# A bound on the bytes of loads under way: adj @ x with residual and layer norm on 8 cores

### What is the reference?

```python
# x: 8192x128, adj: 8192x8192, h: 8192x128, all float32
y = 0.9 * (adj @ x) + 0.1 * h
z = x + y
out = (z - mean(z)) / sqrt(var(z) + 1e-5)      # over the 128 columns
```

### What does the change do?

For each load a table gives the latest of the loads ahead of it that must have landed before it is issued, so that the loads not known to have landed, with the new one, hold at most 6912 columns (3.4 MB) up to piece 18 and at most 4096 columns (2 MB) from piece 19 on. SP waits for that load's semaphore, which counts 16, one from each DMA engine. The load of h is not counted. The wait for the ring stays.

```diff
+def limit_at(i):
+    return 6912 if i < X_TO else 4096
+
+def size_of(load):
+    what, n = load
+    if what == "own":
+        return OWN_SIZES[n] * F
+    return LATE_SIZES[n] * F if what == "late" else columns(n)
+
+ALL_LOADS = LOADS + [("direct", n) for n in range(len(DIRECTS))]
+ALL_SIZES = [size_of(load) for load in LOADS] + [blocks * P for _, _, blocks in DIRECTS]
+
+def landed_before(at):
+    what, n = ALL_LOADS[at]
+    limit = limit_at(len(PIECES) if what == "direct" else max(m for w, m in ALL_LOADS[:at + 1] if w == "adj") if at else 0)
+    on_their_way = ALL_SIZES[at]
+    for before in range(at - 1, -1, -1):
+        on_their_way += ALL_SIZES[before]
+        if on_their_way > limit:
+            return ALL_LOADS[before]
+    return None
+
+LANDED_BEFORE = {ALL_LOADS[at]: landed_before(at) for at in range(len(ALL_LOADS))}
...
                 if load in RAW_NEEDS and RAW_NEEDS[load]:
                     sp.wait_ge(rest_ready, RAW_NEEDS[load])
+                if LANDED_BEFORE[load]:
+                    sp.wait_ge(landed[LANDED_BEFORE[load]], 16)
...
             for n, (_, _, blocks) in enumerate(DIRECTS):
+                before = LANDED_BEFORE["direct", n]
+                if before and before[0] != "direct":
+                    sp.wait_ge(landed[before], 16)
                 source = adj[DIRECT_ENDS[n] - P * P * blocks:DIRECT_ENDS[n]].rearrange("(p w) -> p w", p=P)
                 sp.dma_start(direct[n][:, :], source).then_inc(direct_landed[n], 16)
```

### Where does the old version spend its time?

One profiled execution on the slowest core, in us unless ns is written; L12 is line 12 of the kernel. 1 busy time (PEld: TensorE's weight loads), 2 busy tenths in 40 slices (PEclk: granted clock), 3 DMA queues, 4 the chain that ended last, 5 costly groups with the idle time before them and its releaser, 6 DMA issues.

```text
span 133.4 us, 1357 instructions; the slowest of 8 cores (131.5 to 133.4 us)
## 1 busy us (share of the span) xinstructions
PE 104.6 (78%) x488; PEld 84.1 (63%) x488; DVE 89.8 (67%) x90; ACT 75.8 (57%) x69; POOL 1.1 (1%) x9
## 2 busy tenths in 40 slices
PE   0058679579375999898849878999999899979860
PEld 0035558367154788575537656888887699969860
DVE  0233638377165999496947488958976678988862
ACT  4162555480629485666465747395757657788321
POOL 3000000000000000000000000000000000000000
PEclk9999999977997799999986999999999999999999
DMA  3999999999999999999999999999999999993011
GB/s 88 166 318 253 305 349 346 339 330 346 301 365 335 324 328 326 343 325 327 348 348 323 317 349 351 316 315 348 337 333 334 319 306 326 342 319 133 3 44 39
DMA packets 8790, 38.88 MB, mean 292 GB/s; under 512 B 976, under 2 KB 1744, under 8 KB 6608
## 3 DMA queue, kind: packets, MB, share of 16 engines
q1 hardware_dynamic: 8784, 38.80, 89.6%
HBM read 38.27 MB, written 0.52 MB: 291 GB/s over the span
## 4 chain that ended last, share of the span: by engine, by line
DMA 54%; PE 17%; ACT 12%; DVE 9%; issue 4%; SPq 2%; DVEq 0%; ACTq 0%
DMA raw<-adj 54%; PE acc L483 15%; ACT head L335 11%; DVE rest L428 6%; SPq L257 2%; PE rows L534 1%; ACT normed L310 1%; DVE stats L365 1%; DVE rstd L399 0%; DVE std L394 0%; DVE ratio L389 0%; DVE mean_var L370 0%; ACT normed L345 0%; PE tail L483 0%; DVE centered L446 0%
## 5 line engine op out<-in xcount | busy, mean ns | idle before, releaser
L428 DVE TENSOR_TENSOR rest<-raw,head 128x1024 fp32r<-128x1024 f32 (+4 forms) x48 | 77.4, 1634 | 34.3 <-ACT head L335 27.0
L335 ACT CAST head<-raw 128x1024 fp32r<-128x1024 f32 (+4 forms) x48 | 65.4, 1380 | 44.3 <-DMA raw<-adj 30.4
L483 PE MATMUL acc<-head 128*128 128x512 f32 x56 | 18.0, 449 | 12.2 <-ACT head L335 12.2
L483 PEld LDWEIGHTS acc<-head 128*128 128x128 f32 x56 | 10.8, 205 | 17.5 <-ACT head L335 15.8
L483 PE MATMUL acc<-head,rest 128*128 128x512 f32 x56 | 18.8, 420 | 0.0
L483 PE MATMUL acc<-rest,head 128*128 128x512 f32 x56 | 18.2, 408 | 0.0
L483 PE MATMUL acc<-head,own_head 128*128 128x512 f32 x16 | 7.3, 545 | 10.6 <-ACT head L335 10.6
L483 PE MATMUL tail<-head,late_head 128*128 128x256 f32 x52 | 13.7, 295 | 1.2 <-ACT head L335 1.1
L483 PEld LDWEIGHTS acc<-head,rest 128*128 128x128 f32 x56 | 11.7, 209 | 2.7
L483 PE MATMUL tail<-head,late_rest 128*128 128x256 f32 x52 | 13.1, 283 | 0.0
L483 PEld LDWEIGHTS acc<-rest,head 128*128 128x128 f32 x56 | 11.3, 201 | 2.6
(11 more groups left out here) (55 smaller groups left out, 56.1 us busy)
## 6 DMA issues: line engine op xcount, KB each, us to landing
raw<-adj SPq DMA_DIRECT2D x14, 1152.0 KB, 19.3
raw<-adj SPq DMA_DIRECT2D x28, 512.0 KB, 19.3
raw<-adj SPq DMA_DIRECT2D x3, 1024.0 KB, 14.1
raw<-x_late SPq DMA_DIRECT2D x3, 512.0 KB, 18.2
own<-x_own SPq DMA_DIRECT2D x2, 256.0 KB, 7.4
residual<-h SPq DMA_DIRECT2D x1, 512.0 KB, 23.4
last_x<-x_late SPq DMA_DIRECT2D x1, 256.0 KB, 21.5
raw<-adj SPq DMA_DIRECT2D x1, 256.0 KB, 18.4
```

Of the source, the lines that this page charges most:

```text
L335: nc.scalar.copy(head_of(load), raw_of(load)).then_inc(head_ready, 1)
L428: nc.vector.tensor_tensor(rest_of(load), raw_of(load), head_of(load).bitcast(fp32), ALU.subtract).then_inc(rest_ready, 1)
L483: last = nc.tensor.matmul(bank, x_part(i, first + j), ring[:, at + cols.start:at + cols.stop], start=opens, stop=closes and ends)
```

### What were the times without the change?

| | before |
|---|---|
| median of 3 runs (lowest to highest) | 135.32 us (134.74 to 136.97) |
| the profiled execution's own time | 135.15 us |
| its span on the slowest core | 133.4 us |
| spans of the 8 cores | 131.5 to 133.4 us |
| mean granted TensorE clock of the cores, share of full speed | 0.949 to 0.974 |
| PE, DVE, ACT busy | 78%, 67%, 57% of the span |
| HBM read | 38.27 MB |
| SP waiting for VectorE to free the ring | 73.0 us in 28 waits |

### What was expected?

The prediction took the kernel to be bound by its loads. From 135.3 us it took 1.0 for a smaller engine spread and added 0.3 for idling of fast engines: about 134.6 us, range 132.6 to 136.8.

### What happened to the run time?

Slower: a run takes 4.3% more time than it did.

| | before | after |
|---|---|---|
| median (lowest to highest), 4 runs each | 135.18 us (134.74 to 136.97) | 140.66 us (140.31 to 141.98) |
| ratio, 95% interval | | 1.043 (1.034 to 1.053) |
| the profiled execution's own time | 135.15 us | 140.94 us |
| its spans by core | 131.5 to 133.4 us | 133.1 to 139.2 us |

The account below looks back on a forecast made before the run.

Parts of the forecast that it names:

- the bounded queue never runs short: Load queue under the new limits: 2.3 MB, then 1.5 MB, still queued when the oldest load has landed.
- 2.3 us from issue to landing: Time of a 128 KB store into an idle queue, taken to show a new load arrives before the lagging engine empties.
- The lagging engine: Among the 16 DMA engines, the slow one that a new load should reach before it runs dry.
- The way to a slower kernel: Second part: wandering lag idles each engine in turn, rate falls 4%, 70 us cost 2.8 us: 138.1 us; slower by over 2%, chance 0.10.
- The hoped gain: Spread between the 16 engines: holding the fast ones gives the slow one bandwidth, landing at 114.25 us perhaps 1 us earlier.
- the loads bound the kernel: DMA engines busy nine tenths or more from 3.3 to 120 us, moving about 330 GB/s.
- SP's wait for the ring: SP's wait for the raw buffer, said merely to become a wait for a landing.

### Why was the prediction wrong?

It said 134.6 us, within 2% of before with a chance of 0.73, and the kernel took 140.66 us. The main cause of the outcome is one emptied queue. The load of piece 20 (512 KB of adj) is held by SP until piece 18 (1152 KB, two loads ahead) has landed, because the limit drops from 3.4 to 2 MB while piece 18 still counts with its large size. When it is issued, only piece 19 is queued, 0.5 MB by the table of waits (LANDED_BEFORE), and by the packets in the trace all but 0.03 to 0.10 MB of that has been started; the engines run dry, and in the slowest core the rate from 78 to 82 us is 103 GB/s in place of 343. With this one wait added to the kernel before, and nothing else, the kernel was 2.6% slower (1.018 to 1.035); with the same wait ended one load sooner, when 1.7 MB were queued, 0.0% (0.996 to 1.003).

- The prediction held that the bounded queue never runs short: "When the oldest has landed, 2.3 MB (7 us at 330 GB/s) and then 1.5 MB (4.7 us) are still queued." This is the step that failed. It looked at each part in its steady state and not at the step between them, where pieces 18, 19 and 20 make 4352 columns against 4096 and 0.5 MB is left. It would have been read by working out the table for pieces 19 to 23. The figures are also too high where no limit changes: in the 2 MB part 0.6 to 1.4 MB had not been started when a load was issued, 1.1 MB on average (pieces 24 to 44, 8 cores), 3.4 us and not 4.7 at 330 GB/s, because the engines go on to later loads before the last of the 16 landings of the oldest is told.
- From that it followed that "a new load should reach the engine that lags before it runs dry", with 2.3 us from issue to landing, taken from a 128 KB store at the end of the kernel. A load of 512 KB issued into the near-empty queue in the changed kernel had its first landing 3.0 to 4.3 us and its last 3.3 to 5.4 us after the issue (8 cores). At the issue of piece 20, 0.5 MB would be 1.6 us of work at 330 GB/s, less than any of these, and what was left of it was 0.1 to 0.3 us.
- The lagging engine was the wrong one to guard. The fast engines run dry first: at the issue of piece 20 in core 0, a first engine had finished for 0.76 us (78.80 - 78.04), and of the whole of piece 19 only 0.03 MB had not been started.
- The way to a slower kernel that the prediction named, a lower rate all the way from piece 19 on for 2.8 us, is there, and smaller: with the limit of 2 MB from piece 23 on alone the kernel was 1.1% slower (1.006 to 1.015), about 1.4 us. With 3.4 MB to the end it was 0.5% (1.001 to 1.010). Whether its mechanism, a lag that wanders between the engines so that each idles in turn, is the cause, no run tested.
- The hoped gain, 1 us from a smaller spread of the engines, failed although the spread did shrink. Over pieces 23 to 40 and all cores the time from first to last landing of a load fell from 4.06 to 1.71 us on average, but the last landing of piece 40 came 28.7 us after that of piece 23, before 27.9 us. Holding back the leading engines did not speed up the lagging ones: the spread reads as a lead of some engines, which the limit only took away. That is a reading and not shown, as the same limit also makes the queue short.
- Right was that the loads bound the kernel, that SP's wait for the ring would turn into a wait for landings (73.0 to 1.6 us), and that the limit of 3.4 MB in the first part costs next to nothing: piece 19 landed at 79.3 us before and 78.8 us after, mean of the 8 cores.

### What carries over to other kernels?

Where a limit on work under way changes, or the size of a transfer does, work out for each transfer what is still queued at the moment of its issue, and look at the smallest value and not at the typical one: where the loads bound the kernel, a single gap is paid in the slowest core, which here was 4.4 us late at piece 22 and regained nothing of it by piece 40. Such a table overstates what is left, because a transfer counts as under way until its last engine has told its landing, and the others have gone on by then: 0.5 MB by the table was 0.02 to 0.10 MB not yet started, 1.5 MB was 0.5 to 1.4 MB, 1.7 MB was 0.65 to 1.15 MB. Four points were measured here: nearly nothing left at one issue cost 2.6%, 0.65 to 1.15 MB left at one issue cost nothing, 1.0 MB on average at each of the last issues (pieces 24 to 44) cost 1.1%, and 1.9 MB on average there, with the limit of 3.4 MB throughout, 0.5%. The time from issue to landing has to be seen under the load in question; a small store in a quiet stretch understates it. A queue that SP fills far ahead and that the ring bounds anyway cost nothing here, so there was nothing for a limit to save.

### What did the runs show of the hardware?

The emptied queue does not cost every core the same. In the changed kernel the first landing of piece 20 came 3.0 to 3.2 us after its issue in cores 1, 2, 4 and 7, and 4.2 to 4.3 us in cores 0, 3, 5 and 6: one of each pair (0, 1), (2, 3), (4, 5), (6, 7). (In the second profile of the same kernel only the pairs (4, 5) and (6, 7) split so, 4.4 to 3.1 and 4.2 to 3.1 us.) The split is there before any data moves: in cores 0, 3, 5 and 6 the first packet of piece 20 started 2.3 to 2.5 us after the issue, behind 1.5 to 1.6 us in which no packet started, and in cores 1, 2, 4 and 7 it started about 0.9 to 1.1 us after the issue. Why one core of a pair starts later stays open. Cores 7 and 6 in stretches (start and end, length, PE, PEld, DVE, ACT, POOL, granted clock, DMA share, GB/s), core 7 first:

```profile
74.00:78.00 4.00, 2.44 (x11) 1.69 (x9) 2.62 (x2) 1.80 (x1) 0.00 (x0) 1.00 0.68 174
78.00:80.00 2.00, 1.64 (x6) 1.31 (x7) 1.60 (x1) 1.58 (x3) 0.00 (x0) 0.80 1.03 385
80.00:82.00 2.00, 2.00 (x6) 1.61 (x5) 2.00 (x2) 0.73 (x1) 0.00 (x0) 0.50 1.01 414
```

```profile
78.00:80.00 2.00, 1.65 (x8) 1.04 (x7) 1.78 (x3) 2.00 (x2) 0.00 (x0) 1.00 0.04 14
80.00:82.00 2.00, 2.00 (x9) 1.66 (x10) 2.00 (x1) 0.77 (x1) 0.00 (x0) 1.00 1.02 295
82.00:84.00 2.00, 2.00 (x10) 1.65 (x10) 1.60 (x2) 0.81 (x1) 0.00 (x0) 1.00 0.99 242
84.00:86.00 2.00, 2.00 (x11) 1.65 (x10) 1.23 (x1) 0.89 (x2) 0.00 (x0) 1.00 0.94 272
```

Core 7, whose piece 18 landed first (76.18 against 77.67 us, each from its own start), moved 385 and 414 GB/s where the steady rate was 330; core 6 had 242 to 295 for 6 us after its own gap. From piece 19 to piece 22 the last landings took 5.1 us in core 7 and 10.1 us in core 6; before, 5.2 and 4.8. The cores lost 3.2 us at piece 40 on average (113.8 to 117.0 us), the last of them 5.9 (114.4 to 120.3), and the time is the slowest core's. Core 7 lost nothing (114.3 and 114.2 us). So the uneven part of the loss, 2.7 us in the slowest core, counts in the kernel's time, and what the quick cores keep does not. That the two cores of a pair take bandwidth from each other once data moves fits these rows and those of the kernel before with the one wait added (pieces 19 to 22 in 9.5 us in core 1 and 5.3 in core 0); no run isolated it, and the starts of the cores are not aligned in the traces. The Trainium skill, "HBM Reference", section "Specifications (TRN2)", says that two cores of a domain share its bandwidth, and that a core streaming alone goes above its share of about 358 GB/s, to about 425. The 385 and 414 GB/s of core 7 fit this; that core 6 was idle at that very time is not shown.

The Trainium skill, "DMA: Bandwidth & Descriptors", section "Anatomy of one DMA — SWDGE (gpsimd) path", fits 2.0 us plus bytes over 436 GB/s to a transfer issued by GpSimd; by it, an estimate, 512 KB would take 3.2 us. The traces show 3.3 to 3.6 us from issue to last landing in the quicker core of each pair and 4.9 to 5.4 in the other, for a load issued by SP: the estimate fits the quicker one, and is 1.7 us or more short of the other.
